# Eight token buffers in the first stage, and projection pieces in quarters: attention and feed-forward layer on eight cores

### Which function is being tuned?

```python
# x: (4, 4096, 1024) float32; 16 heads of 64; hidden size 3072, int32 weights scaled by 1/127
x = x + layernorm(attn(layernorm(x), ...))
x = x + layernorm(ffn(layernorm(x), ...))

def attn(tokens, norm_w, Wq, Wkv, Wout, Wg):
    x = rmsnorm(tokens, norm_w)
    q = x @ Wq;  k, v = split(x @ Wkv)               # into 16 heads
    sim = einsum('bhid,bhjd->bhij', q, k) * 64 ** -0.5   # causal mask
    out = einsum('bhij,bhjd->bhid', softmax(sim), v)
    return (sigmoid(x @ Wg) * out) @ Wout             # one gate per head

def ffn(x, w_gate, w_up, w_down):
    return (silu(x @ wg.T) * (x @ wu.T)) @ wd.T
```

### Which lines change?

`xt` has eight buffers in place of four, and the loads of x wait for the normalization of the tile eight earlier. The weight units that were loaded between the last tiles come after them; GpSimd's conversion of `wout` waits for the last transpose, since its memory now lies under `xt`. The projection pieces of the later groups are cut into four parts (80 units per group over 35 batches, two or three in a batch) in place of two (40 units, one or two in a batch).

```diff
@@ -48,7 +48,8 @@
                + [("v", p) for p in range(NSB)])
 NPIECE = len(PIECES_NEXT)
 NKQ = 12
-UNITS_BY_BATCH = [min(2 * NPIECE, -(-2 * NPIECE * (b + 1) // 35))
+NPART = 4
+UNITS_BY_BATCH = [min(NPART * NPIECE, -(-NPART * NPIECE * (b + 1) // 35))
                   for b in range(BATCHES_PER_GROUP)]
 
 
@@ -78,7 +79,7 @@
     if g + 1 >= NG:
         return []
     u0 = UNITS_BY_BATCH[b - 1] if b else 0
-    return [(g + 1, u // 2, u % 2) for u in range(u0, UNITS_BY_BATCH[b])]
+    return [(g + 1, u // NPART, u % NPART) for u in range(u0, UNITS_BY_BATCH[b])]
 
 
 def build_program():
@@ -106,7 +107,7 @@
             return stack.enter_context(nc.sbuf_tensor(name, shape, dt))
 
         const_in = sem("const_in")
-        x_ld = [sem(f"x_ld{k}") for k in range(4)]
+        x_ld = [sem(f"x_ld{k}") for k in range(8)]
         stats_ok = sem("stats_ok")
         sd_ok = sem("sd_ok")
         rs_ok = sem("rs_ok")
@@ -192,7 +193,7 @@
 
         ph1 = ExitStack()
         sb(ph1, "xatt_hole", [128, DC, S], BF16)
-        xt = sb(ph1, "xt", [128, 4, D], F32)
+        xt = sb(ph1, "xt", [128, 8, D], F32)
         xn = sb(ph1, "xn", [128, 4, D], BF16)
         ph1.close()
 
@@ -283,13 +284,16 @@
             sp.dma_start(out=identb[:], in_=identb_in).then_inc(const_in, 16)
             for t in range(1, 4):
                 sp.dma_start(out=xt[:, t, :], in_=x_tile(t)).then_inc(x_ld[t], 16)
-            for u in range(4):
+            for u in range(3):
                 load_unit(u)
             for t in range(4, NTILE):
-                sp.wait_ge(xn_ok, t - 3)
-                sp.dma_start(out=xt[:, t % 4, :], in_=x_tile(t)).then_inc(x_ld[t % 4], 16)
-                if t >= 26 and t % 2 == 0:
-                    load_unit(4 + (t - 26) // 2)
+                if t >= 8:
+                    sp.wait_ge(xn_ok, t - 7)
+                sp.dma_start(out=xt[:, t % 8, :], in_=x_tile(t)).then_inc(x_ld[t % 8], 16)
+                if t == 7:
+                    load_unit(3)
+            for u in range(4, NFIRST_UNITS):
+                load_unit(u)
             for u in range(NFIRST_UNITS, len(WUNITS)):
                 load_unit(u)
                 store_unit(u - 2)
@@ -357,6 +361,8 @@
                                     normw[:].unsqueeze(2).broadcast_to([128, DC, H]),
                                     ALU.mult).then_inc(w_cv, 1)
                 elif what[0] == "wo":
+                    if what[1] == 0:
+                        p.wait_ge(tp_ok, NTILE)
                     p.tensor_copy(wout[:, what[1], :], src).then_inc(w_cv, 1)
                 else:
                     f = FFN_SEQ[what]
@@ -387,11 +393,11 @@
                                     xn[:, tile % 4, dc * 128:(dc + 1) * 128], identb[:])
                 i.then_inc(tp_ok, 1)
 
-            def project(g, n, half):
+            def project(g, n, part):
                 kind, p = (PIECES_FIRST if g == 0 else PIECES_NEXT)[n]
                 seq = NPIECE * g + n
                 bank = psB[:, piece_bank(g, n), :]
-                if half == 0:
+                if part == 0:
                     if n == 0:
                         t.wait_ge(w_cv, WINDEX[("w", g, 2)] + 1)
                     if g == 0:
@@ -400,21 +406,19 @@
                     else:
                         t.wait_ge(proj_ev, seq)
                 if kind == "v":
-                    for q in (2 * half, 2 * half + 1):
-                        for dc in range(DC):
-                            tok = (4 * p + q) * 128
-                            i = t.matmul(bank[:, q * 128:(q + 1) * 128],
-                                         xatt[:, dc, tok:tok + 128],
-                                         wsl[:, g % 2, 2, dc, :],
-                                         start=(dc == 0), stop=(dc == DC - 1))
+                    tok = (4 * p + part) * 128
+                    for dc in range(DC):
+                        i = t.matmul(bank[:, part * 128:(part + 1) * 128],
+                                     xatt[:, dc, tok:tok + 128], wsl[:, g % 2, 2, dc, :],
+                                     start=(dc == 0), stop=(dc == DC - 1))
                 else:
-                    for dc in range(4 * half, 4 * half + 4):
+                    for dc in (2 * part, 2 * part + 1):
                         if kind == "k":
                             w, rhs = wsl[:, g % 2, 1, dc, :], xatt[:, dc, p * 512:(p + 1) * 512]
                         else:
                             w, rhs = wsl[:, g % 2, 0, dc, :], own_cols(xatt[:, dc, :], 2 * p, 2)
                         i = t.matmul(bank, w, rhs, start=(dc == 0), stop=(dc == DC - 1))
-                if half == 1:
+                if part == NPART - 1:
                     i.then_inc(proj_ok, 1)
 
             def gate_tiles(s):
@@ -438,8 +442,8 @@
                     t.wait_ge(xatt_odd, 2 * s)
                     for n, (kind, p) in enumerate(PIECES_FIRST):
                         if (p if kind != "q" else 2 * p + 1) == s - 1:
-                            project(0, n, 0)
-                            project(0, n, 1)
+                            for part in range(NPART):
+                                project(0, n, part)
                     gate_tiles(s - 1)
 
             def scores(b):
@@ -597,7 +601,7 @@
                     t = 4 * s + k
                     if t >= 4:
                         a.wait_ge(tp_ok, t - 3)
-                    a.activation(out=xn[:, t % 4, :], in_=xt[:, t % 4, :], func=AF.Identity,
+                    a.activation(out=xn[:, t % 4, :], in_=xt[:, t % 8, :], func=AF.Identity,
                                  scale=rs[:, sl, k:k + 1],
                                  bias=nmr[:, sl, k:k + 1]).then_inc(xn_ok, 1)
                 for k in (1, 3):
@@ -690,10 +694,10 @@
                 sl = s % 2
                 for k in range(4):
                     t = 4 * s + k
-                    v.wait_ge(x_ld[t % 4], 16 * (t // 4 + 1))
+                    v.wait_ge(x_ld[t % 8], 16 * (t // 8 + 1))
                     for hf in range(2):
                         i = v.bn_stats(bst[:, 2 * k + hf, :],
-                                       xt[:, t % 4, hf * 512:(hf + 1) * 512])
+                                       xt[:, t % 8, hf * 512:(hf + 1) * 512])
                 i.then_inc(dve_chain, 1)
                 v.wait_ge(dve_chain, chain + 1)
                 if s >= 2:
@@ -793,8 +797,8 @@
                     v.tensor_copy(oall[:, g, 256 * j:256 * j + 256],
                                   psB[:, 3, :].bitcast(BF16)[:, 0:256]).then_inc(oall_ok, 1)
                 if b < NBATCH:
-                    for g, n, half in pieces_of(b):
-                        if half == 1:
+                    for g, n, part in pieces_of(b):
+                        if part == NPART - 1:
                             evacuate(g, n)
 
             def rows_scale(i, k, chain, ok):
```

### Where does the old version spend its time?

How to read it: one execution, slowest core, us unless ns; L and a number is a source line. 1 busy time by engine, 2 the same in 40 slices (tenths; PEclk the granted TensorE clock), 3 DMA queues, 4 the chain that set the end, 5 groups by cost and what they waited for, 6 DMA issues and landing times.

```text
span 1446.5 us, 32720 instructions; the slowest of 8 cores (1436.9 to 1446.5 us)
## 1 busy us (share of the span) xinstructions
PE 1258.3 (87%) x12672; PEld 719.6 (50%) x12672; DVE 498.8 (34%) x1045; ACT 732.9 (51%) x842; POOL 170.2 (12%) x127
## 2 busy tenths in 40 slices
PE   1656998989989899899987767699989989998997
PEld 1434565565756657566664333344434444443443
DVE  4554435334252432533332166411221131222212
ACT  3433786777878688787789644311121121112111
POOL 1003403113031220400000043100000000000000
PEclk9777999999999999999999999999999999999999
DMA  5548824518054260700000222844134314413411
GB/s 167 172 134 242 250 65 137 171 29 248 34 176 133 81 228 2 244 21 2 2 2 2 89 88 88 260 147 146 44 126 151 102 57 162 152 53 117 148 57 58
DMA packets 52245, 165.92 MB, mean 115 GB/s; under 512 B 5760, under 2 KB 6016, under 8 KB 52096
## 3 DMA queue, kind: packets, MB, share of 16 engines
q1 hardware_dynamic: 52096, 163.83, 35.6%
HBM read 136.55 MB, written 27.26 MB: 113 GB/s over the span
## 4 chain that ended last, share of the span: by engine, by line
PE 67%; ACT 11%; issue 7%; DVE 6%; DMA 6%; POOL 2%; SPq 1%; ACTq 0%; DVEq 0%; POOLq 0%
PE psA L557 22%; PE psB L579 11%; PE psB L416 9%; PE psA L460 9%; ACT pt L624 7%; PE psB L489 7%; PE psB L406 7%; DMA xt<-x 4%; POOL x L371 2%; DVE pt L766 2%; ACT xn L600 1%; DVE bst_sb L813 1%; DMA gu<-gub 1%; ACT ybuf L641 1%; DVE bst_sb L695 1%
## 5 line engine op out<-in xcount | busy, mean ns | idle before, releaser
L624 ACT ACTIVATE pt<-psA 128x1024 bf16<-128x1024 f32 x576 | 528.0, 978 | 140.2 <-PE psA L460 138.4
L557 PE MATMUL psA<-x2t,gu 128*128 128x512 bf16 x1536 | 339.0, 383 | 18.5 <-DVE hT L857 13.7
L557 PEld LDWEIGHTS psA<-x2t,gu 128*128 128x128 bf16 x1536 | 151.2, 99 | 204.8 <-issue 28.5
L416 PE MATMUL psB<-xatt,wsl 128*128 128x512 bf16 x768 | 205.9, 400 | 28.5 <-DVE kt L718 26.5
L460 PE MATMUL psA<-qt,kt 64*128 64x256 bf16 (+1 forms) x2304 | 198.7, 269 | 36.5 <-ACT pt L624 31.2
L489 PE MATMUL psB<-vg,pt 128*128 128x65 bf16 x4352 | 187.9, 194 | 17.7 <-DVE pt L766 17.5
L489 PEld LDWEIGHTS psB<-vg,pt 128*128 128x128 bf16 x4352 | 170.4, 98 | 61.3 <-issue 27.1
L672 ACT ACTIVATE sil<-psA 128x512 bf16<-128x512 f32 x96 | 57.0, 598 | 256.0 <-PE psA L557 255.9
L579 PE MATMUL psB<-wd,hT 128*128 128x512 bf16 x768 | 166.4, 379 | 0.0
L857 DVE TENSOR_TENSOR hT<-sil,psA 128x512 bf16<-128x512 bf16 x96 | 65.7, 687 | 282.0 <-ACT sil L672 281.9
L406 PE MATMUL psB<-wsl,xatt 128*128 128x128 bf16 x2048 | 132.5, 219 | 0.0
(11 more groups left out here) (55 smaller groups left out, 577.0 us busy)
## 6 DMA issues: line engine op xcount, KB each, us to landing
gu<-gub SPq DMA_DIRECT2D x96, 512.0 KB, 3.8
xt<-x SPq DMA_DIRECT2D x32, 512.0 KB, 6.3
stage<-wqkv SPq DMA_DIRECT2D x24, 512.0 KB, 6.0
stage<-wgate SPq DMA_DIRECT2D x24, 512.0 KB, 6.1
stage<-wup SPq DMA_DIRECT2D x24, 512.0 KB, 5.7
gub<-wbf SPq DMA_DIRECT2D x48, 256.0 KB, 4.6
stage<-wdown SPq DMA_DIRECT2D x24, 512.0 KB, 5.7
xres<-x SPq DMA_DIRECT2D x16, 512.0 KB, 3.7
```

Source lines behind the costliest of these rows:

```text
L416: i = t.matmul(bank, w, rhs, start=(dc == 0), stop=(dc == DC - 1))
L557: m = t.matmul(psA[:, 2 * (n % 2) + w, :], gu[:, n % 4, w, dc, :], x2t[:, dc, c * 512:(c + 1) * 512], start=(dc == 0), stop=(dc == DC - 1))
L624: a.activation(out=dst, in_=src, func=AF.Exp, scale=0.125).then_inc(exp_ok, 1)
```

### How long did it take before?

| what | value |
|---|---|
| time, median of 3 runs | 1450.46 us (1446.91 to 1594.39) |
| the profiled execution: its own time, its span on the slowest core | 1448.05 us, 1446.5 us |
| cores of the profiled execution | 1436.9 to 1446.5 us |
| busy: TensorE / ScalarE / VectorE / GpSimd | 87% / 51% / 34% / 12% |
| normalizations of stage one (ScalarE, line 600), first and last start | 18.8 us, 131.7 us |
| granted TensorE clock, 60 to 90 us, 90 to 120 us, 180 to 220 us | 0.73, 0.77, 1.00 |
| TensorE busy in 60 to 90 us / in 380 to 460 us | 18.25 of 30 us / 74.82 of 80 us |
| ScalarE busy in 380 to 460 us | 61.75 of 80 us |
| chain that ended last: PE, ACT, issue, DVE, DMA | 67%, 11%, 7%, 6%, 6% |

### What did the forecast say?

Loads of x, then VectorE's own order, were taken to bound stage one, and TensorE, 93% busy, attention. 1450 us less 32 us in stage one plus 53 us of stops gave 1471 us, range 1452 to 1490.

### What happened to the run time?

Run time went up by 2.1%.

| kernel | median | range of its runs |
|---|---|---|
| changed | 1478.58 us | 1477.53 to 1480.88, 4 runs |
| before, on the same chip | 1449.06 us | 1446.91 to 1594.39, 4 runs |

The changed kernel is slower: ratio 1.0211, 95% interval 1.0189 to 1.0233. (Disturbed executions, of which 1594.39 us is one, are left out of every ratio, so a ratio need not be the quotient of two medians.) On core 7, the slowest before, the profiled spans are 1446.5 us before and 1478.5 us after. The slowest core after is core 5: the page, the groups and the two timelines that follow are of core 5, while those of the kernel before are of core 7.

A forecast was written before the change was run, and what follows sets the result against it.

The forecast's parts named there:

- The direction: Whole kernel: 1471 us against 1450 us; chances 0.33 slower by over 2%, 0.62 within 2%, 0.05 faster by over 2%.
- The count of 70 stops and their price: Attention: ten inner piece boundaries within a batch in each of seven groups, 0.95 us of TensorE stop each, 66 us.
- absorption: Attention: short waits for ScalarE's exponentials in the next batch absorb some 0.2 us per stop, leaving about 53 us.
- stage one: Before attention: superblock period falls from about 15.6 to 11 us with eight buffers; seven periods give -32 us.
- The sentence on the other side: Whole kernel: ScalarE's slack absorbs most of the 0.95 us stops while stage one gains 32 us, about 1425 us.

### Why was the prediction right, and which of its steps were not?

The prediction was 1471 us, in a range of 1452 to 1490 us; 1478.58 us was measured. The direction was right, and so was the reason.

**The main cause of the result.** TensorE limits attention, and with quarters ten of a group's 19 inner piece boundaries fall within a batch (one turn of the attention loop), none with halves. There the next piece has to wait until VectorE has emptied the only PSUM bank that the pieces have; on core 7 these 70 waits add up to 68.1 us in attention, which became 73.1 us longer. With the quarters put back to halves and the eight buffers kept, the kernel took 1404.37 us; the quarters cost the 74 us above that. It is not the fineness: with halves whose double batches were moved so that 35 such boundaries arise, the kernel took 1447.90 us, and with quarters whose next piece is begun only after the weighted sums it took 1443.05 us.

**The count of 70 stops and their price.** The prediction made 0.95 us of each, for the evacuation between two pieces, 66 us in all. The trace shows stops of 0.94 us. In attention on core 7 the projections wait 68.1 us for VectorE, and not at all with halves and eight buffers. This step held. That the wait is needed is what the Trainium skill states too (PSUM — Partial Sum Buffer, "PSUM bank collisions raise a hardware error"): guard PSUM by bank and quadrant (32 partitions) and not by address. No run here took the guard away. It also says (Perfetto Trace Analysis, "Optimizing Tensor Performance") that independent groups of matmuls should rotate through different PSUM banks, so that one's evacuation overlaps the next one's matmuls; the 0.94 us are what a boundary costs here without that, and a second bank was not tried.

**The step that failed: absorption.** The prediction let ScalarE's slack give back 0.2 us a stop, 13 us in all, as shorter waits for the exponentials. Those waits grew, from 31.2 us before (30.8 us with eight buffers and halves) to 35.6 us. Attention became 73.1 us longer, not 53. There was little to absorb with in any case: of the 31.2 us, 16.8 us lie in the last group, which projects nothing and has no stop, and only 14.4 us in the seven groups with stops, where they became 19.2 us. ScalarE has slack (61.75 us busy of 80), but it can't work ahead: the stop holds back the scores that feed it. In the trace it stood idle 2.12 us behind one stop of 0.94 us, and its waits for scores rose from 138.4 to 209.5 us in the attention loop. Why the scores wait 4.8 us more than with halves isn't settled. The rise was about the same with 35 stops in halves (35.8 us) and with 70 stops shortened to 0.44 us (35.9 us), so it goes neither with their number nor with their length.

**The other mis-sized term: stage one.** The prediction had 11 us per superblock (9.0 us, and some 13.3 us where a query piece comes in, in turn) and a gain of 32 us. It became 9.5 us ((85.6 - 19.1) / 7, from the starts of the first and the last superblock's normalization on core 7), and the first exponential came 44.5 us earlier. On core 7 five of the seven periods were of 7.9 to 9.8 us and two of 11.1 and 11.2 us. The term had been built with a query piece of 3.6 us, read at a granted clock of 0.73. With the loads ahead, the granted clock of core 5 was 0.92 in 60 to 90 us, and the piece took 1.89 us. The Trainium skill (TensorE: Matmul & The Clock Gate, Part 1) gives start-to-start times of 426.7 ns at 1.2 GHz and about 215.7 ns at 2.4 GHz for matmuls of 512 columns; eight matmuls in 3.57 us before (446 ns each) and in 1.89 us after (236 ns each) lie near these two levels.

**The sum.** The two misses, 12.5 us too little gain and 20 us too little loss, worked against each other; the total missed by 8 us, which is in part luck. The sentence on the other side (about 1425 us, if most of each stop were absorbed) was the opposite of what happened.

### What carries over to other kernels?

Where work is spread in units through a loop, count the places where one unit's buffer is released and taken again between two consecutive instructions of the limiting engine: a finer cut can create them although it adds no work. Let such boundaries fall at the ends of batches (1404 us in place of 1479 us here), or put other work of that engine between release and reuse (1443 us). A change of two parts is timed part by part: here the eight buffers gave 3.3% and the quarters cost 5.5%.

### What did the runs show of the hardware?

- Slack of a downstream engine bought nothing back: ScalarE was busy 77% of the time in attention, and attention became 73.1 us longer for 68.1 us of new waits of TensorE for VectorE, 1.07 us for each.
- Earlier loads also went with shorter matmuls in stage one. In the three stretches of 30 us from 30 to 120 us the eight cores' granted clock was 0.67 to 0.89 before (TensorE busy 15.0 to 19.0 of 30 us) and 0.80 to 0.97 after (22.9 to 26.2 of 30 us), and the projections of 512 columns took 421 ns on average before (core 7) and 392 ns after (core 5), up to 190 us.
- The depth of the loads also removed a spread between cores: with four buffers the first exponential started at 138.1 to 147.2 us on the eight cores before (138.8 to 150.0 us with quarters), with eight buffers at 100.4 to 102.7 us (100.2 to 102.7 us with halves).
